# Spills issued by ScalarE, last states copied by ScalarE, and another order of the first W_out blocks and of some loads, in a scan and quantized-MLP layer

**Profile.** One profiled execution on the slowest core, in us unless ns is written; L12 is line 12 of the kernel. 1 busy time (PEld: TensorE's weight loads), 2 busy tenths in 40 slices (PEclk: granted clock), 3 DMA queues, 4 the chain that ended last, 5 costly groups with the idle time before them and its releaser, 6 DMA issues.

```text
span 683.8 us, 8862 instructions; the slowest of 8 cores (676.7 to 683.8 us)
## 1 busy us (share of the span) xinstructions
PE 625.8 (92%) x2914; PEld 280.8 (41%) x2914; DVE 344.0 (50%) x419; ACT 285.0 (42%) x353; POOL 163.7 (24%) x187
## 2 busy tenths in 40 slices
PE   1789899699888995999999999999999999999995
PEld 0334344244333441444444444444444444444442
DVE  0749998947799965777675202333232222000232
ACT  1336563268788844943046630015660003441000
POOL 5400004055210000400453272224330224000130
PEclk9989999899999996999999999999999999999998
DMA  8999999576667999358533421125300221000111
GB/s 123 181 257 276 234 259 351 207 246 218 209 220 252 325 262 295 127 121 249 184 126 121 118 99 62 62 92 168 110 32 1 93 92 62 1 0 1 62 61 62
DMA packets 20498, 102.99 MB, mean 151 GB/s; under 512 B 2659, under 2 KB 2787, under 8 KB 17510
## 3 DMA queue, kind: packets, MB, share of 16 engines
q1 hardware_dynamic: 18582, 91.94, 41.2%
q0 software_dynamic: 1872, 10.49, 9.5%
HBM read 91.93 MB, written 20.97 MB: 165 GB/s over the span
## 4 chain that ended last, share of the span: by engine, by line
PE 70%; DVE 10%; DMA 9%; issue 7%; ACT 2%; POOL 1%; DVEq 0%; POOLq 0%; ACTq 0%; SPq 0%
PE pO L778 30%; PE pF L757 26%; DMA xr<-xTt 5%; PE pF L692 3%; DVE srb L1064 3%; DMA ospill<-lnr 3%; PE pF L668 3%; DVE samax L1088 2%; PE pF L735 2%; PE pF L778 2%; DVE wfc L1133 2%; DMA rawp<-wpjP 2%; ACT ybuf L901 1%; PE pF L706 1%; PE pO L726 1%
## 5 line engine op out<-in xcount | busy, mean ns | idle before, releaser
L757 PE MATMUL pF<-ybuf,wfc 128*128 128x512 bf16 x1024 | 229.6, 382 | 0.0
L778 PE MATMUL pO<-wpj,G 128*128 128x512 bf16 x960 | 220.0, 381 | 1.2 <-DVE lnr L1203 1.2
L960 ACT ACTIVATE G<-pF,sv,sscal 128x512 bf16<-128x512 f32 x128 | 99.3, 776 | 206.9 <-PE pF L757 206.8
L757 PEld LDWEIGHTS pF<-ybuf,wfc 128*128 128x128 bf16 x1024 | 100.6, 99 | 121.5 <-issue 3.9
L778 PEld LDWEIGHTS pO<-wpj,G 128*128 128x128 bf16 x960 | 94.0, 98 | 114.8 <-issue 3.2
L1203 DVE SCALAR_TENSOR_TENSOR lnr<-pO,sscal,lnr 128x1024 f32<-128x1024 f32 x13 | 16.7, 1283 | 179.9 <-PE pO L778 179.9
L668 PE MATMUL pF<-xr,win 128*128 128x512 bf16 x320 | 74.4, 394 | 24.4 <-DMA xr<-xTt 19.2
L668 PEld LDWEIGHTS pF<-xr,win 128*128 128x128 bf16 x320 | 31.6, 100 | 66.8 <-issue 33.3
L544 POOL TENSOR_TENSOR lnr<-lnr,bbc 128x1024 f32<-128x1024 f32 x14 | 33.9, 2423 | 72.5 <-DMA gbc<-gam 54.3
L1064 DVE TENSOR_TENSOR_SCAN srb<-decay,carry,ub 128x512 f32<-128x512 f32 x32 | 41.0, 1281 | 11.9 <-ACT ub L895 8.7
L895 ACT ACTIVATE ub<-pF,cbb,cb 128x512 bf16<-128x512 f32 x40 | 30.7, 769 | 34.9 <-PE pF L668 33.4
(11 more groups left out here) (105 smaller groups left out, 501.2 us busy)
## 6 DMA issues: line engine op xcount, KB each, us to landing
rawp<-wpjP SPq DMA_DIRECT2D x9, 2048.0 KB, 13.8
rawq<-wfcQ SPq DMA_DIRECT2D x8, 2048.0 KB, 33.6
rre<-wpjP SPq DMA_DIRECT2D x16, 512.0 KB, 12.0
lnr<-xtok SPq DMA_DIRECT2D x14, 512.0 KB, 4.7
aspill<-lnr SPq DMA_DIRECT2D x14, 512.0 KB, 4.0
lnr<-aspill SPq DMA_DIRECT2D x14, 512.0 KB, 3.4
yout<-lnr SPq DMA_DIRECT2D x13, 512.0 KB, 2.6
xr<-xTt POOLq DMA_DIRECT2D x5, 1024.0 KB, 30.5
```

Source lines behind the costliest of these rows:

```text
L757: mm = t.matmul(fb(n), qdst(q)[:, k, 128 * m:128 * m + 128], ybuf[tt][:, k, :], start=(k == 0), stop=(k == NCH - 1))
L778: return t.matmul(pR(b)[:, 512 * h:512 * h + 512], G[:, gslot(m), 128 * (b % 4):128 * (b % 4) + 128], pdst(m)[:, 512 * h:512 * h + 512], s ...
L960: s.activation(G[:, p, :], fb(n), AF.Gelu, bias=col(C_BFC, m), scale=sscal[:, 1:2]).then_inc(f_free, 1)
```

**Starting point.**

- median time, three runs: 684.94 us
- profiled execution, time: 685.33 us
- its span on the slowest core, core 0: 683.8 us
- TensorE busy: 625.8 us (92%)
- DVE busy: 344.0 us (50%)
- ScalarE busy: 285.0 us (42%)
- granted TensorE clock, 85 to 110 us: 1.00
- granted TensorE clock, 125 to 140 us: 0.77
- DMA share, 60 to 110 us: 1.0
- DVE busy of the 30 us from 210 to 240 us: 28.48 us

**Task.**

```
h   = x @ W_in.T + b_in                     # x: 2 x 8192 x 1024
s_t = s_(t-1) * decay + B_p * h_t           # scan along the sequence
out = (C_p * s) @ W_out.T + b_out
x   = layernorm(x + layernorm(out) * gamma + beta)
Wq  = clip(round(W / scale)) * scale        # scale = max|W| / 127 of the whole W
h   = gelu(x @ Wq_fc.T + b_fc + 2 * lora)   # 1024 -> 4096
h   = h @ Wq_proj.T + b_proj + 2 * lora     # 4096 -> 1024
y   = layernorm(x + h)
```

**Patch.** ScalarE itself issues the spill of a block behind its copy, on its own queue; all eight spills of blocks 8 to 15 leave the SyncE queue. The copies of the last states move from DVE to ScalarE. Blocks 2 and 10 of W_out change places, and the cast of block 0 goes ahead of the copy of block 10. Three more things change: the first two loads of W_fc, and the identity matrices behind them, wait until the first own tile of x has landed (two clears move from GpSimd to DVE); the maxima between the scans sit at other scans, and the last four loads of W_proj come in another order; the step that scaled the mean for the second normalization is dropped, its factor going into the constants of ScalarE and GpSimd.

```
-PORD = [(7, 1), (6, 4), (5, 1), (4, 4), (0, 0), (3, 1), (2, 4), (1, 1)]
+PORD = [(7, 1), (6, 4), (5, 1), (4, 4), (3, 0), (1, 1), (2, 4), (0, 0)]
...
-        HALVES = [11, 14, 18, 20, 23, 25, 31, 33, 36, 38]
+        HALVES = [13, 16, 19, 21, 24, 26, 31, 33, 36, 38]
...
                 q.wait_ge(d_win[4], 16)
+                q.wait_ge(d_x[XSLOT[1]], 16)
                 load_q(0)
                 load_q(1)
+                q.dma_start(out=idb[:], in_=identb).then_inc(d_idb, 16)
...
                 load_q(7)
-                spill_o(8)
...
...
-                g.memset(nhalf[:], -0.5)
-                g.memset(lnr[0][:], 0.0).then_inc(c_nh, 1)
                 load_tile(0)
...
-                    g.tensor_scalar(veps[:, 1:2], ssq2[:, b:b + 1], 1.0 / D, EPS, ALU.mult,
+                    g.tensor_scalar(veps[:, 1:2], ssq2[:, b:b + 1], 1.0 / D ** 3, EPS, ALU.mult,
...
-                for b in (0, 8, 1, 9, 10, 2, 11):
+                for b in (0, 8, 1, 9, 2, 10, 11):
...
+                def keep(n):
+
+                    e = n % 8
+                    s.wait_ge(s_scan, n + 1)
+                    s.activation(carry[:, e:e + 1], srb[:, n % 2, TT - 1:TT], AF.Identity,
+                                 scale=col(C_HM, 0) if n < 8 else 1.0).then_inc(s_carry, 1)
...
+                    if b >= NHALF:
+                        s.wait_ge(e_free, 2 * j + 2)
+                        s.dma_start(out=ospill[b], in_=esl(j)[:]).then_inc(d_os[j % 2], 16)
...
                 for n in range(WG):
                     evac_u(n)
+                    if n >= 2:
+                        keep(n - 2)
                     if n - 2 >= 8:
                         y_cast(n - 2)
                 e_evac(8)
+                keep(WG - 2)
                 y_cast(WG - 2)
+                keep(WG - 1)
                 y_cast(WG - 1)
                 e_evac(9)
                 z_square(0)
+                z_cast(0)
                 e_evac(10)
-                z_cast(0)
...
+                v.memset(nhalf[:], -0.5).then_inc(c_nh, 1)
+                v.memset(lnr[0][:], 0.0).then_inc(c_nh, 1)
...
                     scan(n)
-                    if n:
-                        keep(n - 1)
...
-                    ln_stat2(b)
```

More of the change, by code:

```diff
@@ L113, in build_nc @@
         sum2 = sb("sum2", [128, NB], F32)
-        nmu2 = sb("nmu2", [128, NB], F32)
         ssq2 = sb("ssq2", [128, NB], F32)
@@ L228, in build_nc @@
         l_add = sm("l_add")
-        l_mu2 = sm("l_mu2")
         l_sq2 = sm("l_sq2")
@@ L284, in _ @@
                 q.dma_start(out=sv[:], in_=cvec).then_inc(d_const, 16)
-                q.wait_ge(c_nh, 1)
+                q.wait_ge(c_nh, 2)
                 for p in (0, 32, 64):
                     q.dma_start(out=lnr[0][p:p + 1, :], in_=bout).then_inc(d_bout, 16)
-                q.dma_start(out=idb[:], in_=identb).then_inc(d_idb, 16)
-                q.dma_start(out=onb[:], in_=onesb).then_inc(d_idb, 16)
-                q.dma_start(out=idf[:], in_=identf).then_inc(d_idb, 16)
                 def load_q(n):
@@ L307, in spill @@
                     q.dma_start(out=aspill[b], in_=xsl(b)[:]).then_inc(d_sp[xs_no(b)], 16)
[L309 to L312, removed]
                 def load_o(b):
@@ L364, in _ @@
                 q.wait_ge(d_win[4], 16)
+                q.wait_ge(d_x[XSLOT[1]], 16)
                 load_q(0)
                 load_q(1)
+                q.dma_start(out=idb[:], in_=identb).then_inc(d_idb, 16)
+                q.dma_start(out=onb[:], in_=onesb).then_inc(d_idb, 16)
+                q.dma_start(out=idf[:], in_=identf).then_inc(d_idb, 16)
                 q.wait_ge(f_full, 8)
@@ L386, in _ @@
                 q.dma_start(out=araw[:], in_=afc4).then_inc(d_la, 16)
-                spill_o(9)
                 spill(0)
-                spill_o(10)
                 load_x(2)
-                spill_o(11)
                 spill(1)
@@ L395, in _ @@
                 load_x(5)
-                spill_o(12)
-                spill_o(13)
                 spill(2)
                 load_x(6)
-                spill_o(14)
                 q.wait_ge(s_la, 2)
@@ L404, in _ @@
                 spill(4)
-                spill_o(15)
                 load_x(7)
@@ L512, in _ @@
                     load_win(i)
-                g.memset(nhalf[:], -0.5)
-                g.memset(lnr[0][:], 0.0).then_inc(c_nh, 1)
                 load_tile(0)
                 load_tile(1)
+                g.wait_ge(c_nh, 2)
                 g.wait_ge(d_bout, 48)
@@ L563, in rstd2 @@
                     g.wait_ge(l_pw2, b + 1)
-                    g.tensor_tensor(nb2[:, b:b + 1], nmu2[:, b:b + 1], rs2[:, b:b + 1], ALU.mult).then_inc(l_rs2, 1)
+                    g.tensor_scalar(nb2[:, b:b + 1], sum2[:, b:b + 1], rs2[:, b:b + 1], -1.0 / D, ALU.mult,
+                                    op1=ALU.mult).then_inc(l_rs2, 1)
                 def rstd3(b):
@@ L920, in z_square @@
                 def z_square(b):
-                    s.wait_ge(l_mu2, b + 1)
+                    s.wait_ge(l_add, b + 1)
                     z_place(b)
-                    s.activation(zsl(b), xsl(b)[:], AF.Square, bias=nmu2[:, b:b + 1],
+                    s.activation(zsl(b), xsl(b)[:], AF.Square, scale=-float(D), bias=sum2[:, b:b + 1],
                                  accum_out=ssq2[:, b:b + 1]).then_inc(l_sq2, 1)
@@ L1066, in scan @@
                                          ALU.mult, ALU.add).then_inc(s_scan, 1)
[L1068 to L1076, removed]
                 def amax_q(q, h):
@@ L1187, in ln_add @@
                                            ALU.add, accum_out=sum2[:, b:b + 1]).then_inc(l_add, 1)
-                def ln_stat2(b):
-                    v.wait_ge(l_add, b + 1)
-                    v.tensor_single_scalar(nmu2[:, b:b + 1], sum2[:, b:b + 1], -1.0 / D, ALU.mult).then_inc(l_mu2, 1)
                 def ln(b):
@@ L1237, in _ @@
                         amax_q([0, 1, 2, 3, 5][i // 2], i % 2)
-                keep(WG - 1)
                 ln(0)
@@ L1267, in _ @@
                     amax_p(p - 2, 1)
-                    if norm:
-                        ln_stat2(b)
                     fold_fc(n + 3)
```

**Forecast.** TensorE was taken as nearly gapless after about 300 us, so gains in the first 270 us, limited by transfers and DVE, should stay: 4 + 2 + 4 + 6 + 2 = 18 us, less 2, giving 669 us, range 660 to 679.

**After the run.** Run time went up by 0.8%.

| | before | after |
|---|---|---|
| median time, four runs of each in the same job | 685.15 us (684.27 to 685.84) | 690.36 us (689.14 to 690.93) |
| ratio, with its 95% interval | | 1.008 [1.0063, 1.0098] |
| span of the slowest core, and mean of the eight cores | 683.8, 680.5 us | 689.3, 683.1 us |
| granted TensorE clock, 60 to 110 us (core 0) | 1.00 | 0.86 |
| TensorE busy, 60 to 110 us (core 0) | 46.63 us | 33.45 us |

A forecast was written before the change was run, and what follows sets the result against it.

The forecast's parts named there:

- the strongest way to slower: W_fc loads: transfers already at capacity, held-back loads late for their maxima, DVE stalls in order; about 690 us, slower 0.06.
- First own tile of x earlier: Start: TensorE's 5.5 us wait for this tile, sharing DMA engines with two W_fc loads, shrinks by holding them back; 4 us.
- Copies leave DVE: Scans, paced by DVE: 32 copies of last states, about 4 us, leave DVE; at most 3.1 us reach TensorE, counted 2.
- The first spill: First early-block spill: off the queue behind W_fc loads, it frees 8 us of TensorE's; 4 counted.
- the next limit is DVE: After the spill: DVE, with maxima of W_fc then normalizations, limits next, so only 4 of the 8 us count.
- The last W_proj load: End of quantization: issued one round of folds sooner, so the wait goes, 6 us, plus 2 us of half-speed matmuls.
- The 2 us that the prediction took off for block 2's new place: W_out: block 2 moves ahead of its normalization and may wait; 2 us subtracted from the gain.

**Why the prediction was wrong.**

It forecast 669 us, a gain of 16, with 0.06 for slower; the kernel takes 690.36 us where it took 685.15. It did name late W_fc loads, at about 690 us, as the strongest way to slower, but put them down to something else; that this figure fits the measured one is luck.

**The main cause is three moved lines that the prediction never priced.** The change moves three small loads (two identity matrices and ones, 384 rows of 256 to 512 bytes) from the start of SyncE's queue to just behind the second load of W_fc. At that time GpSimd's queue is busy with tiles of x and W_out, and the rows of the small loads have to take turns with its large packets. The third load of W_fc, behind them, landed at 87 us instead of 72 (core 0, as are the next figures); DVE stood 14.37 us before the maximum that needs it, with the scans behind it in order; TensorE stood 14.86 us; W_out began at 109.21 us instead of 98.68. With the three loads put back ahead and all else as changed, the kernel took 685.4 us, so that 5.0 of the lost 5.2 us came back. In the kernel before, moving these three loads alone cost 7.9 us (692.57 against 684.7). The prediction took the hold-back (the first two W_fc loads wait until the first own tile of x has landed) for the only thing that happens to W_fc's loads.

**"The held-back W_fc loads arrive late."** The forecast's strongest way to slower: the hold-back makes the loads late, DVE stalls in order, about 690 us. The stall came, but the hold-back was not needed for it: without the hold-back the changed kernel took 691.52 us and DVE still waited 13.9 us for the same load. With the small loads out of the way the hold-back does delay the third load (76 to 81 us with it, 69 to 71 without), but the time was no longer for it (685.4 us with it, 686.83 without).

**First own tile of x earlier, counted 4 us.** The step itself was right: 32.85 us against 37.38. But TensorE's next stretch waits for DVE's scans and for the maxima between them, and these wait for W_fc: even with the small loads put back ahead, DVE waited 2.1 to 7.5 us for the third, delayed load, and W_out started at 102.7 us with the hold-back and 96.8 without it (means of the cores; 97.8 in the kernel before). So the hold-back that brought the tile forward cost 5.9 us at W_out.

**Copies leave DVE, counted 2 us.** With the small loads ahead and no hold-back, W_out started 1.0 us earlier than in the kernel before. That is what the copies and the other moves gave together there; the copies alone were not measured. None of it was left at the first fold of W_fc, where quantization starts (166.8 us against 164.5).

**The first spill, 8 us free at TensorE, counted 4.** ScalarE's wait of 9.8 us and TensorE's 6.7 us did go. In the changed kernel they would most likely have gone anyway, with W_out 10.5 us later: the kernel before with the three small loads alone moved has neither wait, with its spills still in SyncE's queue. But with the small loads ahead and no hold-back, where W_out is early, ScalarE waited at most 3.8 us for a spill and TensorE at most 0.9 us behind it, where TensorE waited 3.5 to 7.5 us before (over the cores); so this step was right. The step that failed is "the next limit is DVE". The next limit is the transfers of W_fc and of x: the DMA share is 1.00 from 60 to 110 us and 0.95 up to 125 (core 0 before), and the last load of W_fc lands at 125 to 128 us (means of the cores) in every kernel that loads it whole, whenever the others were issued. x of block 2, the next to be normalized from there, comes behind it, at 134.4 us; GpSimd stood 12.08 us for it in the kernel before, and DVE behind GpSimd. This load of x waits for the store of block 0, and the store stands in SyncE's queue behind the last two W_fc loads. In the kernel before, core 0, their issues are:

```profile
117.18 0.33 SPq L307 DMA_DIRECT2D aspill<-lnr  x1
...
132.30 0.33 SPq L303 DMA_DIRECT2D lnr<-xtok  x1
```

The store landed at 132.2 us, 15.0 us after its issue. With W_out a microsecond earlier (small loads ahead, no hold-back) it landed at 129 to 135 us over the cores, no earlier than before (129 to 132). So TensorE's freed time was waited out again before the first fold. Putting the spills back on SyncE's queue changed 685.4 to 684.1 us; loading 1.5 MB less of W_fc, with the same work on the engines that pace, took 4.5 us off the kernel before (681.31 against 685.81), with its spill still in the way. That these bytes hold the fold up is shown; whether by the DMA engines' capacity or by their place in the queue ahead of that store is not.

**The last W_proj load, counted 6 + 2 us.** The forecast was that the load, issued one round of folds sooner, lands sooner and the wait goes. It was indeed issued earlier against the folds, at 242.07 us, but landed 20.48 us later; the one before took 11.55 us from 245.58. Both stand in the chain of work that ended last:

```profile
242.07 20.48 DMA rawp<-wpjP
```

in the kernel after, and before:

```profile
245.58 11.55 DMA rawp<-wpjP
```

In the 16 us from 240 the DMA share was 0.99 (0.96 before): the load stood behind others that were still on their way (the load of the tile ahead of it landed at 246.50 us, 4.4 us after this issue; before, at 241.18, 4.4 us ahead of it). In the means of the cores the load went out 70.0 us after the first fold instead of 78.7, took 18.9 us instead of 10.9, and landed 88.9 us after the fold instead of 89.6. DVE waited 6.02 us for it (6.20 before). The prediction took the earlier issue for an earlier landing.

**How the loss shrinks on its way.** In the means of the cores W_out starts 11.6 us later, the first fold 4.5, the maximum of W_proj 3.7, and the span is 2.6 us longer: later waits take some of the delay up, that for x of block 2 first (GpSimd waited 10.1 to 13.1 us for it over the cores before, 1.8 to 4.2 after). The slowest core lost 5.5 us.

**What stays open.** The spans spread more in the changed kernel (676.0 to 689.3 us over the cores, 676.7 to 683.8 before), so of the 5.5 us of the slowest core half is not in the mean; which cores are slow changes from run to run, and the cause was not found. And whether the place of the later x loads in their queue matters was not isolated: when block 2's load was put on ScalarE's queue, ScalarE issued it late, at 133.40 us, and the kernel took 690.34 us. The 2 us that the prediction took off for block 2's new place were not measured by themselves.

**What to carry to other kernels.**

When a line moves in a queue, price what stands behind it as well as the line itself: a load of many short rows belongs where nothing urgent stands behind it, and not between large loads that an in-order engine waits for. Here that place was the start, where the DMA engines were just as busy (share 1.03 from 8 to 24 us) but the first W_fc load behind the rows went out only at 27.92 us. In a stretch where the DMA share is near 1.0, a wait that ends at a transfer was shortened here by fewer bytes and not by an earlier issue. And a wait that a change removes counts only if the next thing the same stage needs was already there; look up the landing time of that next transfer first.

**What the runs showed of the hardware.**

- **Two queues take turns by packet, whatever the packet's size.** From 58 to 78 us GpSimd's queue and SyncE's queue moved 277 and 290 packets in the changed kernel, 201 and 205 before. On core 3 of the changed kernel, from 62 to 74 us, they moved 146 and 145, of 2.00 and 0.03 MB. A short row took some 15 to 40 ns, but then stood through one packet of the other queue, of 0.92 us on average (80.0% of the 20 us of 16 engines, over 277 packets). 384 rows are 24 for each of the 16 engines; 24 such turns are an estimated 22 us. The small loads were in at 15 to 25 us from the start of the queue, and at 54 to 82 us from the new place. The Trainium skill, "DMA: Bandwidth & Descriptors", section "Queues, rings and completion order", says that each engine goes round the queues that have work, at packet granularity; the trace agrees (277 to 290).
- **A load is there when the last of its 16 shares is.** With the small loads moved alone, on the slowest core, 15 shares of the third W_fc load had landed by 69.7 us and the 16th at 86.9 us, and DVE's maximum began at 87.00 us. Of the last small load, ahead of it, one share was late too (15 by 72.2 us, the 16th at 78.8); that both were on the same DMA engine fits, but the trace doesn't name the engine.
- **A scan can run slower beside GpSimd's work.** In the traces of all ten kernels and cores, the 2872 scans with no work of GpSimd beside them took 1.19 to 1.29 us; the 60 that ran within its adds took 1.26 to 3.32 us, half of them over 2.69. So it is not each time. One that was slowed, with the small loads back ahead, core 0, ran within two adds:

```profile
107.39 5.58 POOL L530 TENSOR_TENSOR lnr<-lnr,bbc 128x1024 f32<-128x1024 f32 x2 [54.49 <-DMA gbc<-gam]
108.17 2.65 DVE L1067 TENSOR_TENSOR_SCAN srb<-decay,carry,ub 128x512 f32<-128x512 f32 x1
```
